# The last step of a state-space scan: sum decay x C x old state in a bank of its own

## The diff under test

In step 7 the new state itself isn't stored, since no step follows. The output is split as sum over n of (decay x old state x C) plus (sum over n of B x C) x delta x u plus u x D. VectorE writes decay x C x old state straight into a slot of `hc` in one operation per state. ScalarE writes the second term once, into a slot taken in order behind state 3, from a scalar `cb_last` that VectorE forms ahead of the scan. All of it is summed in PSUM bank 5, where state 0 opens the sum, and the skip row joins behind state 5. The gate of step 6 stands behind state 5 instead of 3, and the two parts of its norm behind states 11 and 13 instead of 9 and 11. The loop of VectorE runs over steps 2 to 6, and step 7 is written out.

```diff
+FRESH = 3
...
+        def last_slot(n):
+            return (n + 1 + int(n > FRESH)) % WRING
...
-            def skip_sum(t):
-
-                need(pe, y2_s, t)
+            def skip_sum(t, Y=ps[:, 4, :]):
+
+                if t < T - 1:
+                    need(pe, y2_s, t)
                 pe.wait_ge(st_u, 16 * (t + 1))
...
-            for t in range(1, T):
+            for t in range(1, T - 1):
                 skip_sum(t)
...
+            pe.wait_ge(side_e, len(side))
+            for n in range(NST):
+                state_sum(last_slot(n), yl_s, n + 1, n == NST - 1, Y_last, n == 0)
+                if n == FRESH:
+                    state_sum((FRESH + 2) % WRING, hc_s, NST * (T - 2) + 2, False, Y_last)
+                if n == FRESH + 2:
+                    skip_sum(T - 1, Y_last)
+                if n == 5:
+                    out_proj(T - 2)
+                elif n == 13:
+                    turn_x1(T - 2)
             pe.wait_ge(side_e, len(side))
...
-                need(act, h_s, NST * (t - 1) + n + 1 - RING)
+                if t == T - 1 and n >= RING:
+                    act.wait_ge(yl_s, n + 1 - RING)
+                else:
+                    need(act, h_s, NST * (t - 1) + n + 1 - RING)
...
+            def fresh_share():
+
+                act.wait_ge(cb_s, 4)
+                act.wait_ge(y_s, NST * (T - 2) + FRESH + 3 - WRING)
+                act.activation(hc[:, (FRESH + 2) % WRING, :], du_r[:, T - 1, :], ACT.Copy, scale=cb_last).then_inc(hc_s, 1)
...
                 for n in range(NST):
                     decay(t, n)
-                    if n >= BEHIND:
+                    if n >= BEHIND and t < T - 1:
                         weigh(t, n - BEHIND)
-                    elif carried:
+                    elif n < BEHIND and carried:
                         weigh(t - 1, NST + n - BEHIND)
+                    if t == T - 1 and n == FRESH + 2:
+                        fresh_share()
...
-            for n in range(BEHIND):
-                weigh(T - 1, NST + n - BEHIND)
...
+            dve.wait_ge(cb_s, 2)
+            dve.tensor_tensor(cb_n[:, :], bc[:, T - 1, 0:NST], bc[:, T - 1, NST:2 * NST], ALU.mult).then_inc(cb_s, 1)
             step_inputs(0)
+            dve.wait_ge(cb_s, 3)
+            dve.tensor_reduce(cb_last, cb_n[:, :], AX.X, ALU.add).then_inc(cb_s, 1)
...
+            def last_state(n):
+
+                dve.wait_ge(da_s, NST * (T - 2) + n + 1)
+                dve.wait_ge(hc_s, NST * (T - 3) + n + 2)
+                dve.wait_ge(y_s, NST * (T - 2) + 1 + n + int(n > FRESH) - WRING + 1)
+                dve.scalar_tensor_tensor(hc[:, last_slot(n), :], ps[:, n % RING, :], step_b(T - 1, NST + n), H[:, n, :],
+                                         ALU.mult, ALU.mult).then_inc(yl_s, 1)
+
+            def last_step():
+                for n in range(NST):
+                    last_state(n)
+                    if n == 5:
+                        gate(T - 2)
+                    elif n == 11:
+                        norm1_stats(T - 2)
+                    elif n == 13:
+                        norm1(T - 2)
...
             scan_step(1)
-            with dve.Fori(2, T) as t:
+            with dve.Fori(2, T - 1) as t:
                 scan_step(t)
+            last_step()
```

More of the change, by code:

```diff
@@ L124, in decoder_layer @@
         stats2, aggr2 = small[:, 48:54], small[:, 54:56]
-        cb0 = small[:, 62:63]
+        cb0, cb_last = small[:, 62:63], small[:, 18:19]
         spare = small[:, 63:64]
@@ L218, in decoder_layer @@
         arg_s = sem("arg_s"); da_s = sem("da_s"); dah_s = sem("dah_s"); h_s = sem("h_s")
-        cb_s = sem("cb_s"); hc_s = sem("hc_s"); y_s = sem("y_s"); udm = sem("udm")
+        cb_s = sem("cb_s"); hc_s = sem("hc_s"); yl_s = sem("yl_s"); y_s = sem("y_s"); udm = sem("udm")
         st_x = sem("st_x"); st_z = sem("st_z"); st_u = sem("st_u")
@@ L527, in side_job @@
                 last.then_inc(side_m, 1)
-            Y = ps[:, 4, :]
+            Y_last = ps[:, 5, :]
             def turn_onto(o, src, start, stop):
@@ L533, in turn_onto, with state_sum @@
                                  skip_group_check=True)
-            def skip_sum(t):
-                need(pe, y2_s, t)
+            def skip_sum(t, Y=ps[:, 4, :]):
+                if t < T - 1:
+                    need(pe, y2_s, t)
                 pe.wait_ge(st_u, 16 * (t + 1))
                 for c in range(CI):
-                    last = turn_onto(Y[:, c * P:(c + 1) * P], ud_t[:, c * P:(c + 1) * P], c == 0, False)
+                    last = turn_onto(Y[:, c * P:(c + 1) * P], ud_t[:, c * P:(c + 1) * P], c == 0 and t < T - 1, False)
                 last.then_inc(udm, 1)
-            def state_sum(slot, count, last_state):
-                pe.wait_ge(hc_s, count)
+            def state_sum(slot, done, count, last_state, Y=ps[:, 4, :], first_state=False):
+                pe.wait_ge(done, count)
                 for c in range(CI):
-                    last = turn_onto(Y[:, c * P:(c + 1) * P], hc[:, slot, c * P:(c + 1) * P], False, last_state)
+                    last = turn_onto(Y[:, c * P:(c + 1) * P], hc[:, slot, c * P:(c + 1) * P], first_state and c == 0, last_state)
                 last.then_inc(y_s, 1)
@@ L568, in _ @@
             skip_sum(0)
-            state_sum(0, 1, True)
+            state_sum(0, hc_s, 1, True)
             pe.wait_ge(ld["wout"], 16)
-            for t in range(1, T):
+            for t in range(1, T - 1):
                 skip_sum(t)
                 for n in range(NST):
-                    state_sum((n + 1) % WRING, NST * (t - 1) + n + 2, n == NST - 1)
+                    state_sum((n + 1) % WRING, hc_s, NST * (t - 1) + n + 2, n == NST - 1)
                     if n in PE_SIDE:
@@ L1259, in gate @@
             def gate(t):
-                dve.wait_ge(y_s, NST * t + 1)
+                dve.wait_ge(y_s, NST * t + 1 + int(isinstance(t, int) and t == T - 1))
                 dve.wait_ge(st_z, 16 * (t + 1))
                 need(dve, op_s, t)
-                dve.tensor_tensor(yT[:, :, :].rearrange("p c n -> p (c n)"), ps[:, 4, :], zs_t[:, :],
+                dve.tensor_tensor(yT[:, :, :].rearrange("p c n -> p (c n)"), ps[:, 5 if isinstance(t, int) and t == T - 1 else 4, :], zs_t[:, :],
                                   ALU.mult).then_inc(y2_s, 1)
```

## What the kernel has to compute

```python
def step(h, inp):
    d_t, u_t, B_t, C_t = inp
    dA = jnp.exp(d_t[..., None] * A)
    h = dA * h + (d_t * u_t)[..., None] * B_t[:, None, :]
    y = jnp.einsum('bdn,bn->bd', h, C_t)
    return (h, y)
...
y = (ys + us * D[None, None, :]) * _silu(zs)
out = jnp.einsum('md,lbd->lbm', out_proj_w, y)
```

## Baseline

| | us |
|---|---|
| median of 3 runs | 531.21 |
| the 3 runs | 529.97 to 535.25 |
| the profiled execution's own time | 533.35 |
| its span | 531.5 |
| PE busy | 430.6 (81%) |
| DVE busy | 404.7 (76%) |
| ACT busy | 311.5 (59%) |
| POOL busy | 217.2 (41%) |

### Its profile

How to read it: one execution, slowest core, us unless ns; L and a number is a source line. 1 busy time by engine, 2 the same in 40 slices (tenths; PEclk the granted TensorE clock), 3 DMA queues, 4 the chain that set the end, 5 groups by cost and what they waited for, 6 DMA issues and landing times.

```text
span 531.5 us, 10547 instructions
## 1 busy us (share of the span) xinstructions
PE 430.6 (81%) x3616; PEld 345.8 (65%) x3616; DVE 404.7 (76%) x742; ACT 311.5 (59%) x722; POOL 217.2 (41%) x157
## 2 busy tenths in 40 slices
PE   4979923838777586777999999999999999998733
PEld 1435623527667475666888888888888888887512
DVE  1967699978999969996575687877778777876453
ACT  3666996959999969985143444535255453525320
POOL 2300009985987949780323232323233232322010
PEclk9999975978899879967999999999999999999765
DMA  8942633053011511103000000000000000000000
GB/s 295 389 205 81 195 93 108 20 120 110 21 41 30 145 54 51 39 21 123 22 1 2 11 2 22 0 0 20 0 20 0 20 0 0 20 0 20 1 10 10
DMA packets 18652, 30.85 MB, mean 58 GB/s; under 512 B 2112, under 2 KB 11712, under 8 KB 17920
## 3 DMA queue, kind: packets, MB, share of 16 engines
q1 hardware_dynamic: 18624, 30.49, 17.4%
HBM read 24.16 MB, written 6.32 MB: 57 GB/s over the span
## 4 chain that ended last, share of the span: by engine, by line
PE 40%; issue 19%; DVE 19%; ACT 9%; POOL 8%; DMA 3%; SPq 1%; DVEq 1%; POOLq 0%; ACTq 0%
PE ps L410 33%; POOL reg_b L1059 5%; PE ps L532 3%; DVE reg_b L1256 3%; PE ps L629 2%; ACT hc L854 2%; DMA ud_t<-ud_dram 2%; POOL reg_b L1082 2%; DVE ps L1249 2%; DVE ps L1246 2%; DVE reg_b L1309 1%; ACT reg_b L944 1%; ACT ps L846 1%; DVE reg_b L1194 1%; POOL small L1064 1%
## 5 line engine op out<-in xcount | busy, mean ns | idle before, releaser
L1059 POOL TENSOR_TENSOR reg_b<-reg_c,reg_a 128x1024 f32<-128x1024 f32 x56 | 130.4, 2369 | 58.8 <-DVE reg_c L1199 58.6
L1082 POOL TENSOR_TENSOR reg_b<-reg_b 128x768 f32<-128x768 f32 x32 | 58.0, 1811 | 134.5 <-DVE reg_b L1309 107.3
L410 PE MATMUL ps<-x1T,Mw 128*128 (+1 forms) x768 | 95.2, 281 | 0.0
L410 PEld LDWEIGHTS ps<-x1T,Mw 128*128 128x128 f32 x768 | 89.9, 195 | 4.4 <-issue 3.9
L854 ACT ACTIVATE hc<-reg_b,bc 128x512 f32<-128x512 f32 x112 | 80.4, 718 | 20.9 <-PE ps L532 14.7
L532 PE MATMUL ps<-ident,hc 128*128 128x128 f32 x452 | 73.0, 309 | 19.7 <-ACT hc L854 19.3
L1256 DVE SCALAR_TENSOR_TENSOR reg_b<-reg_c,bc,ps 128x512 f32<-128x512 f32 x112 | 81.8, 736 | 0.0
L532 PEld LDWEIGHTS ps<-ident,hc 128*128 128x128 f32 x452 | 58.9, 160 | 30.5 <-ACT hc L854 29.3
L1249 DVE TENSOR_TENSOR ps<-ps,reg_b 128x512 f32<-128x512 f32 x96 | 65.7, 690 | 8.9 <-ACT ps L846 8.8
L846 ACT ACTIVATE ps<-reg_b 128x512 f32<-128x512 f32 x112 | 66.2, 592 | 4.1 <-POOL reg_b L1059 4.1
L944 ACT ACTIVATE reg_b<-ps,small 128x128 f32<-128x128 f32 x128 | 45.1, 367 | 24.5 <-DVE small L1314 24.5
(11 more groups left out here) (143 smaller groups left out, 709.9 us busy)
## 6 DMA issues: line engine op xcount, KB each, us to landing
reg_a<-a_dram SPq DMA_DIRECT2D x4, 1024.0 KB, 7.3
Mw<-w_o SPq DMA_DIRECT2D x1, 2048.0 KB, 15.3
ud_dram<-reg_b SPq DMA_DIRECT2D x4, 512.0 KB, 4.4
zs_dram<-x1T SPq DMA_DIRECT2D x4, 512.0 KB, 3.7
ud_t<-ud_dram SPq DMA_DIRECT2D x8, 256.0 KB, 3.1
zs_t<-zs_dram SPq DMA_DIRECT2D x8, 256.0 KB, 2.6
xw<-x_fm SPq DMA_DIRECT2D x2, 512.0 KB, 6.1
mring<-w_q SPq DMA_DIRECT2D x4, 256.0 KB, 4.1
```

Source lines behind the costliest of these rows:

```text
L410: return pe.matmul(o, l, r, start=start, stop=stop)
L1059: pool.tensor_tensor(dA[:, g % RING], delta_r[:, bass.ds(t, 1), :].to_broadcast([P, SA, DI]), Abc[:, g * SA:(g + 1) * SA, :], ALU.mult).th ...
L1082: pool.tensor_tensor(rq[:, g % 2].rearrange("p a c n -> p (a c n)"), pc[:, g % 2].rearrange("p a c n -> p (a c n)"), psn[:, g % 2].rearran ...
```

## Expected

VectorE's two passes were taken to bound the last scan step, with GpSimd's arguments the next limit. From 531.2 us, 8.1 less, 1.0 back for TensorE and 0.3 for setup led to 524.0 us as written, range 521.0 to 528.0.

## On the chip

Faster: a run takes 1.5% less time than it did.

The changed kernel takes 525.18 us (median of 4 runs, 524.34 to 525.42) against 531.18 us before. The recorded ratio to before is 0.9848, with a 95% interval of 0.9807 to 0.9889; the quotient of the two medians is 0.9887, near the upper end of it. The profiled execution of the kernel before took 533.35 us, some 2 us above its own median, so the two traces differ by more (8.2 us of span) than the medians do (6.0 us). The lower rows of the table come from one trace of each kernel, and which of them hold the 2 us that the medians don't show is open.

The account below looks back on a forecast made before the run.

Parts of the forecast that it names:

- The terms of the sum: Whole kernel: 8.1 us less in the last scan step, 1 us back for TensorE, about 0.3 us for the setup.
- VectorE's second pass: Last scan step: two VectorE passes over every state set the pace; one falls away, 16 x about 0.69 us.
- GpSimd's arguments: Last scan step: eight operations forming the decay arguments, 18.64 us until 237.51, unshortened by the change, claimed as the next limit.
- a tail of 4.0 us: After GpSimd's last argument: power 0.7, norm 0.6, two products 1.5 and sum 1.2 us, ending at 241.5.
- The power: GpSimd's operation after its last argument, awaited by the previous step's norm; claimed to precede the last two products, 0.7 us.
- TensorE's lag: Last scan step: slow transposes with the output projection among them leave a lag only slowly made up, 1 us.
- the last sum: TensorE's sum of the last state, just ahead of the attention projection, priced at 1.2 us from 1.16 us before.
- The copy read as starting at 247.05: ScalarE's last weighing copy before the change, taken as second of a pair of 1.38 us, ending near 248.43.
- The setup: Two small VectorE operations added by the change, claimed to cost about 0.3 us.
- The attention simply starts earlier: Attention part after the last scan step: bound by TensorE, so it should only start earlier; no size of its own.
- The slower ending: Last scan step: slow TensorE's four-slot ring holds VectorE, nothing gained, 532 us; within 1% 0.26, slower by over 1% 0.04.

## Afterwards

### Why the prediction was right, and where a step of it missed

The forecast was 524.0 us, and 525.18 us was measured. The direction and the size came out. The reasons did in part. The terms of the sum, 531.2 - 8.1 + 1.0 + 0.3, give 524.4 us; the 524.0 put down lies 0.4 us lower, and no term stands for that.

- **VectorE's second pass set the pace, and its removal is the gain: right.** This is the main cause of the measured outcome. VectorE was busy for 21.94 of 22.11 us in the last step before the change and for 12.86 of 16.41 us after it. With the second pass alone put back, everything else as changed, the kernel took 531.58 us, 0.9973 of the time before (interval 0.9940 to 1.0005), while the change as a whole gives 0.9848. The own bank by itself, with both passes kept, took 532.78 us (0.9988, 0.9959 to 1.0018): TensorE started 3.6 us sooner and then waited for the states. The removed pass was counted as 16 x 0.69 = 11.0 us beside a fall of VectorE's work from 22 to 13 us; the fall measured is 9.1 us, as two passes of one state took 1.25 us together and the one product takes 0.70. The sum didn't use this term.

- **GpSimd's arguments are the next limit: this step missed.** The prediction priced the step from the end of GpSimd's last argument, by a tail of 4.0 us, as the next limit. With those arguments cut to half of the channels (the rest left out) GpSimd was done 4.8 us sooner, and the first projection came at 23.72 us behind the first argument instead of 23.64. What held the step was TensorE: with half of the transposes of the state sums the projection came at 21.57 us, and only then did the power follow the last argument without a wait. The power, which stands in the forecast tail with 0.7 us, held nothing in the changed kernel: it was over at 239.97, and VectorE's products of states 12 and 13 kept the norm until 240.62.

- **TensorE's lag takes back 1 us: the mechanism was right, its size too small.** The lag goes the way that was foreseen (slow transposes, then skip row and output projection among them, and slots that fill), but it also delayed the statistics of the step before, and behind them, in VectorE's own order, two more products and the norm that stands ahead of the last two. Half of the transposes brought 2.07 us. The tail behind GpSimd was priced too long in turn: 241.02 - 238.08 = 2.94 us in the run with half of the transposes, where 4.0 had been written. Most of that is the last sum, priced at 1.2 us as it ran before at the low clock; it took 0.54 us. (The copy read as starting at 247.05 is the first of its pair; the end at 248.43, which the price rests on, is right.) The two errors cancelled, so that the match for the step is luck: 241.5 + 1.0 - 218.87 = 23.6 us was forecast for the stretch from first argument to projection, and 23.64 was measured.

- **The setup costs 0.3 us: not seen.** The last step began 0.51 us later, but that shift is there before the two added operations of VectorE, which form the scalar of the second term: ScalarE's first pass over delta started at 32.2 us before and at 32.7 after, and the last softplus operation of VectorE, behind both, at 78.27 and 78.79. The added operations lie in time in which VectorE waits for ScalarE: behind the second of them it waited 2.95 us for it.

- **The attention simply starts earlier: nearly.** Its first projection also ran faster, 2.84 us instead of 4.49; the granted clock from there to the second projection was 1.00 instead of 0.73. This was not in the sum. From the second projection on, both kernels took 275 us.

- **The slower ending, in which TensorE would run slowly through the whole step:** of the changed step the clock was low only in the first part (0.56 from 226.81 to 233.95 us, then 1.00), as the windows below show, so that ending did not come.

In terms of the trace: 7.08 us in the step, 1.38 us between the projections and 0.25 us behind them, less 0.51 us of later start, make the 8.2 us by which the spans differ.

### What to carry to other kernels

The last iteration of a recurrence owes nobody its state, so the pass that stores it can be dropped there; this is worth at most what that pass weighs on the engine that sets the pace, and less where another engine takes over: here VectorE's work in the step fell by 9.1 us, and the 16 passes were worth 6.3. When the pace-setter is relieved, price every other engine to the end with the small jobs put among its work, and not only the one whose stream ends last: here TensorE with 14.78 us of work in 16.41 was the limit, and GpSimd, from whose last argument the time had been counted, had slack. Reducing each rival's load in turn and reading the place of one instruction behind a fixed one settles such a question better than times whose runs spread as widely as the effect.

### What the runs showed of the hardware that was not expected

The changed kernel came to the attention with TensorE at the higher of its two levels (2.4 GHz at a granted clock of 1.00, 1.2 GHz at 0.50), the kernel before with TensorE at the lower. The windows of the kernel before, from the last states of step 6 to the second projection (stretch, its length, then busy time and instructions of TensorE, its weight load, VectorE, ScalarE and GpSimd, granted clock of TensorE, DMA share, GB/s):

```profile
226.30:231.92 5.62, 2.22 (x8) 1.42 (x8) 5.62 (x10) 5.58 (x10) 5.62 (x3) 0.50 0.01 3
231.92:240.67 8.75, 8.48 (x50) 8.00 (x51) 8.58 (x16) 7.11 (x14) 5.93 (x4) 0.77 0.17 45
240.67:249.59 8.92, 5.72 (x31) 4.37 (x31) 7.01 (x12) 5.95 (x10) 0.21 (x1) 0.81 0.48 169
249.59:256.06 6.47, 6.44 (x35) 5.95 (x35) 2.51 (x3) 0.00 (x0) 0.00 (x0) 0.73 0.00 0
```

And the same of the changed kernel:

```profile
219.38:226.81 7.43, 3.73 (x27) 2.55 (x26) 7.43 (x13) 6.30 (x13) 7.43 (x4) 0.96 0.19 53
226.81:233.95 7.14, 7.13 (x37) 6.73 (x37) 5.12 (x9) 5.64 (x11) 7.14 (x4) 0.56 0.01 2
233.95:239.19 5.24, 5.24 (x40) 4.65 (x38) 3.71 (x8) 3.34 (x6) 4.09 (x2) 1.00 0.24 75
239.19:243.02 3.83, 2.69 (x19) 1.95 (x19) 3.28 (x6) 0.39 (x2) 0.55 (x1) 1.00 0.19 42
243.02:248.11 5.09, 4.79 (x37) 4.30 (x35) 2.57 (x4) 0.00 (x0) 0.00 (x0) 1.00 0.71 268
```

In both, TensorE had come out of a stretch with gaps (3.73 us of work in 7.43 in either trace), behind which the clock was low. After the change it was busy for 7.13 of 7.14 us, the clock rose to 1.00, and it stayed there through the projection. Before, the clock rose too while TensorE was busy for 8.48 of 8.75 us; then TensorE was busy for 5.72 of 8.92 us ahead of the projection, and the clock from the projection to the next one was 0.73. The Trainium skill, "TensorE: Matmul & The Clock Gate", Part 1, says that "the default state is throttled, and activity releases the throttle"; the rise in these rows agrees. That denser work is what brought the higher clock to the projection is not shown: in the kernel before with only the bank of the last sum moved, TensorE had the work of the kernel before, with gaps, and still came to the projection at the higher level (2.96 us instead of 4.49). The stretches of that kernel, the last one from the first projection to the second:

```profile
237.25:244.41 7.16, 3.28 (x20) 2.09 (x20) 6.99 (x14) 6.04 (x11) 1.39 (x2) 0.96 0.00 0
244.41:250.40 5.99, 5.54 (x23) 4.34 (x24) 4.07 (x7) 3.57 (x6) 0.00 (x0) 0.50 0.74 252
250.40:255.34 4.94, 4.90 (x35) 4.41 (x35) 2.51 (x3) 0.00 (x0) 0.00 (x0) 0.98 0.00 0
```

It took 532.78 us, no less than the kernel before. Each is one profile, so how often the projection gets the higher clock in any of these kernels is open.

GpSimd's arguments took the same time beside one VectorE pass per state as beside two: 2369 ns in the mean before and 2368 after, and the eight of the last step 18.64 us beside two VectorE passes per state, 18.66 beside one. VectorE's passes there read one tensor from SBUF and one from PSUM. The Trainium skill, "SBUF — State Buffer", section "Who interferes with whom", says that a VectorE instruction with at most one SBUF input, outside its two-port modes, doesn't contend with GpSimd; these rows agree.

VectorE's product with a scalar alone, from PSUM to `hc`, took 737 ns in the kernel that split the fused product in two again, no less than the full step's operation on two tensors (735 ns): leaving out the second tensor saved nothing here.
